# Last head group of a conv, attention and mixture-of-experts kernel: the first image's normalisation, router product and picks one step later

## The chip, the cores and the metric

The kernel runs on the 8 cores of one Trainium2 chip. Each core takes 2 of the 16 images and talks to no other core. The metric is device time in microseconds of the slowest core. All times below are microseconds unless marked ns. Engines: PE (TensorE, matmuls), DVE (VectorE), ACT (ScalarE), POOL (GpSimd), SP (SyncE, which here issues the DMAs).

## The reference

Input x is 16 images of 64 x 32 x 32. Three parts follow each other:

```python
# 1. two binarised 3x3 convolutions with batch norms, + x, clip to [-1, 1]; the result as 1024 tokens of 64
# 2. two depth steps, each: two sparse attentions, then a feed-forward layer
for l in range(DEPTH):
    for j in range(2):
        i = l * 2 + j
        h = layernorm(x, ln_a_g[i], ln_a_b[i])
        x = x + nsa(h, Wq[i], Wk[i], Wv[i], Wg[i], Wo[i])
    h = layernorm(x, ln_f_g[l], ln_f_b[l])
    h = h @ W1[l] + b1[l]
    h = jnp.where(h > 0, h, 0.01 * h)
    x = x + h @ W2[l] + b2[l]
```

nsa has 8 heads of 32. A query attends to block means (blocks of 4 tokens), to its own block and the best other block, and to a window of 2; each of the three is a softmax with a gate, and their sum goes through Wo. 3. The tokens of part 1 and the result of part 2 are added and normalised; a router picks the best 2 of 8 experts for each token, with a softmax over the two logits as weights; each expert is 64 to 256, gelu, 256 to 64.

## The kernel before

The program has three blocks: convolution, attention, experts. A block ends on all engines together: the next one's first instruction starts when the last engine has come to its end. A core's tokens of one image are 8 tiles of 128 x 64.

**Head groups, units, steps.** The attention block walks 16 head groups (GIS = 16: 4 layers x 2 images x 2 groups of 4 heads). A group has 12 units (UNITS = 12): each head in pieces of 4, 2 and 2 tiles. Engines run one loop over steps k = 0 to 11. In step k each engine does its part of unit k and of the units 1, 2 and 3 behind. PE: the scores of unit k (line 1135), for unit k−3 the gather of selected keys and values (L1207), for k−2 the compressed output (L1186) and the first-hit product (L1170), for k−1 the transposed scores (L1149 to L1156). DVE: the maximum of unit k's scores (c_scores, L1364), for which PE waits ahead of the next unit's scores; products and sums with the selected keys of unit k−3 (k_selected L1377, f_scores L1384), for which ACT's copy of the gather (v_sel, L879) has to be there. After the last group three more steps, 12 to 14, finish units 9 to 11.

**The group before.** During group gi, POOL forms the weighted values of group gi−1, tile by tile (v_prod, L450 to L467, two buffers), and DVE sums them up to o_tok (L1458): by the table SUMS tiles 0 to 3 in steps 6 to 9, tiles 4 and 5 in step 10, 6 and 7 in step 11. POOL may write tile j when the sum of tile j−2 is done.

**Pieces.** Small products that belong to no unit (output projection, feed-forward, the next group's keys and queries) are "pieces" on two PSUM banks in turn. A table STEPS gives each the step in which PE does it, at the end of the step; ACT and DVE take its result at the beginning of their next step.

**The first image's router in the last group.** Group 15 belongs to the second image, so the first image's tokens are ready, and its part of the expert block's front is done in this group's steps: `first_image_norm` in three parts on DVE (0: add and mean; 1: centring and square, L89 and L92; 2: variance, L94 and L95), `NORM_AT` says in which steps. POOL turns the variance into a reciprocal deviation (L100, a power). It does so between the values of tiles 3 and 4 of group 14, and goes no further till the variance is there:

```python
if j == PAIR_TILES and gi == GIS - 2:
    deviation(None)
```

`first_image_normed` on DVE multiplies (L105, NORMED_AT). PE transposes the tokens (pieces n0 and n1, L78), ACT and DVE split them into two parts (h_stack, L879 and L1334), PE forms the logits (piece r, L1585). DVE then makes the picks (`route_picks`, 12 small instructions, and the difference of the two logits, L1560 to L1567), ACT the exponential (`margin_exps`, L1025), DVE the weights (`route_weights`, 6 small instructions, L1573 to L1578).

**The end of the block.** After step 14: DVE the softmax inputs of group 15 (L1401 to L1417), PE the output projection of group 14 (o_tok transposed L1088, ACT's copies to o_t, product L1091), DVE its addition to the residual (L1296), the softmax sums (L1426 to L1430) and weights (L1436, L1437), and `fill_rows` (L1551), the last instruction.

Of the kernel before, what the change touches and what calls it, by code (L numbers as in the profile page):

```python
# [40 lines left out]
UNITS = GH * len(UNIT_TILES)  # L41
# [28 lines left out]
def spread(ap, n):  # L70

    return ap.unsqueeze(ap.ndim).to_broadcast(list(ap.shape) + [n])
# [327 lines left out]
def as_jh(t):  # L400

    return t.rearrange("p (j h) -> p j h", h=GH)
# [75 lines left out]
def attention_phase(nc, io, st):  # L478
# [8 lines left out]
    with ctx:  # L487
# [70 lines left out]
        m = {**{n: sem(n) for n in names}, **st.loads}  # L558
# [17 lines left out]

        SOURCES = {"r": ROUTED[0:2], "y": ["o0", "o1"], "U0": ["F0"], "U1": ["F1"], "Y": ["U0", "U1"], "k": NORMED}
        START, TAIL = -1, GIS
        STEPS = {"o0": 0, "o1": 0, "y": 1, "F0": 3, "F1": 3, "U0": 4, "U1": 4, "Y": 5, "n0": 10, "n1": 10, "r": 11}
        STEPS_SAME_H = {"k": 2, "q0": 3, "q1": 4, "t0": 5, "t1": 6, "t2": 6, "t3": 7, "t4": 7, "t5": 8, "t6": 9, "t7": 10}  # L580
        STEPS_NEXT_H = {"h0": 5, "h1": 5, "k": 6, "q0": 7, "q1": 7, "t0": 8, "t1": 8, "t2": 9, "t3": 9, "t4": 10, "t5": 10, "t6": 11, "t7": 11}
        STEPS_AFTER_FFN = {"h0": 7, "h1": 7, "k": 8, "q0": 8, "q1": 9, "t0": 9, "t1": 10, "t2": 10, "t3": 11, "t4": 11, "t5": 12, "t6": 12, "t7": 12}

        CENTRED_AT, FFN_CENTRED_AT = STEPS["y"] + 1, STEPS["Y"] + 1

# [16 lines left out]
        def plan_pieces():  # L602

            plan, count = {}, 0
            for period in range(START, TAIL + 1):
                out, nxt, steps, named = period - 2, period + 1, dict(STEPS), []
                if 0 <= out < GIS:
# [60 lines left out]
        with nc.Block() as block:  # L668
# [209 lines left out]
            def _(act):  # L878
# [107 lines left out]
                def step(gi, k):  # L986

                    for p in at_step(gi, k - 1):
                        piece(p)
                    one, two, three = (behind(gi, k, lag) for lag in (1, 2, 3))  # L990
                    if three:
                        keep_selected(*three, 0)
                    if two:
                        keep_compressed(*two)
                        pick_first(*two)
                    if three:
                        keep_selected(*three, 1)
                    if k < UNITS:
                        max_parts(gi, gi % GROUPS, k)
                    if one:  # L1000
                        probabilities(*one)
                        hot_keys(*one)
                    if k == 4 and gi:
                        softmax_exps(gi - 1, (gi - 1) % GROUPS)
# [17 lines left out]
                def margin_exps():  # L1022

                    act.wait_ge(m["margin_ready"], 1)
                    nc.scalar.activation(st.moe.ratio, st.moe.ratio, ACT.Exp).then_inc(m["ratio_ready"], 1)  # L1025
# [25 lines left out]
                            expert_weights()  # L1051
                for k in range(UNITS, UNITS + 3):
                    step(GIS - 1, k)
                    if k == UNITS + 1:
                        margin_exps()
                for p in PLAN[TAIL]:
                    piece(p)
# [183 lines left out]
            def _(dve):  # L1241
# [143 lines left out]
                                    k_sel[k % 2][:, 0:T, :].rearrange("p t (c d) -> p t c d", d=DH), X_AXIS, ALU.add).then_inc(m["k_sel_ready"], 1)  # L1385


                PICKS_AT, ROUTE_AT = UNITS, UNITS + 2

                NORM_AT, NORMED_AT = [7, 8, 8], 9  # L1390
                SM_FIRST, SM_SECOND, SM_STEPS = 3, 6, 7

                def softmax_inputs(gi, g):
# [26 lines left out]
                def softmax_sums(gi, g):  # L1420

                    chain = Chain(dve, m["c_step"], gi * SM_STEPS, SM_FIRST)
                    ef, ew, ec = exf[g], exw[g], exc[g]
                    dve.wait_ge(m["ex_out"], gi + 1)
                    total = o_cmp[g][:, :, :, DH]
                    chain(tt(as_jh(den[:, 0, :]), as_jh(ec[:, 0, :]), total, ALU.mult))  # L1426
                    v.tensor_reduce(den[:, 1, :], ef[:].rearrange("p j h c -> p (j h) c"), X_AXIS, ALU.add)
                    tt(den[:, 2, :], ew[:, 0, :], ew[:, 1, :], ALU.add)
                    chain(tt(den[:, 0, :], den[:, 0, :], ec[:, 1, :], ALU.add))
                    chain(v.tensor_scalar(den[:, 0, :], den[:, 0, :], TINY, None, ALU.max))  # L1430
                    chain.finish(SM_SECOND)

                def softmax_weights(gi):

                    chain = Chain(dve, m["c_step"], gi * SM_STEPS, SM_SECOND)
                    chain(v.scalar_tensor_tensor(out=gate[:], in0=gate[:], scalar=1.0, in1=den[:], op0=ALU.add, op1=ALU.mult))  # L1436
                    v.reciprocal(den[:], gate[:]).then_inc(m["den_ready"], 1)  # L1437
                    chain.finish(SM_STEPS)
# [93 lines left out]
                route = Chain(dve, m["route_step"], 0)  # L1532
                for k in range(UNITS, UNITS + 3):
                    step(GIS - 1, k)
                    if k == PICKS_AT:
                        route_picks(nc, route, st).then_inc(m["margin_ready"], 1)
                    if k == ROUTE_AT:
                        dve.wait_ge(m["ratio_ready"], 1)
                        route_weights(nc, route, st, 0)
                last, g = GIS - 1, (GIS - 1) % GROUPS  # L1540
                softmax_inputs(last, g)
                for p in PLAN[TAIL]:
                    piece(p)
                softmax_sums(last, g)
                softmax_weights(last)
                fill_rows(nc, st, 0)


def fill_rows(nc, st, k):

    return nc.vector.tensor_copy(st.moe.w_rows[:, :, :, 0:EXPERTS],  # L1551
                                 st.moe.weights[:, k * BLK:(k + 1) * BLK, :].unsqueeze(2).to_broadcast([P, BLK, 2, EXPERTS]))


def route_picks(nc, step, st):

    moe, v = st.moe, nc.vector
    ranks = st.rank[:].unsqueeze(1).to_broadcast([P, TILES, EXPERTS])
    for hit, top in zip(moe.hit, moe.top):
        step(v.tensor_reduce(top, moe.logits, X_AXIS, ALU.max))  # L1560
        step(v.tensor_tensor(hit, moe.logits, spread(top, EXPERTS), ALU.is_equal))
        step(v.tensor_tensor(hit, hit, ranks, ALU.mult))
        step(v.tensor_reduce(moe.best, hit, X_AXIS, ALU.max))
        step(v.tensor_tensor(hit, hit, spread(moe.best, EXPERTS), ALU.is_equal))
        if hit is moe.hit[0]:
            step(v.scalar_tensor_tensor(out=moe.logits, in0=hit, scalar=-3e38, in1=moe.logits, op0=ALU.mult, op1=ALU.add))
    return v.tensor_tensor(moe.ratio, moe.top[1], moe.top[0], ALU.subtract)  # L1567


def route_weights(nc, step, st, b):  # L1570

    moe, v = st.moe, nc.vector
    step(v.tensor_scalar(moe.top[0], moe.ratio, 1.0, None, ALU.add))  # L1573
    step(v.reciprocal(moe.best, moe.top[0]))
    step(v.tensor_tensor(moe.ratio, moe.ratio, moe.best, ALU.mult))
    step(v.tensor_tensor(moe.hit[0], moe.hit[0], spread(moe.best, EXPERTS), ALU.mult))
    step(v.tensor_tensor(moe.hit[1], moe.hit[1], spread(moe.ratio, EXPERTS), ALU.mult))
    step(v.tensor_tensor(moe.weights[:, b * TILES:(b + 1) * TILES, :], moe.hit[0], moe.hit[1], ALU.add))  # L1578
# [642 lines left out]
```

## Time and profile before

| | us |
|---|---|
| median of 3 runs | 1113.49 |
| lowest, highest | 1110.4, 1166.28 |
| profiled execution, time | 1113.31 |
| its slowest core (4), span | 1111.6 |
| PE busy | 1011.8 (91%) |
| DVE busy | 795.9 (72%) |
| ACT busy | 790.1 (71%) |
| POOL busy | 655.6 (59%) |

The span is from the first to the last instruction of a core; the time has some 2 us around it. A busy share is an average over all stages, and says nothing of one of them. The last head group lies at about 902 to 974 us of core 4's span, and the stretch of the change at 938 to 974. In a timeline a row is one instruction, or several alike merged (xN), with its start and its duration; "[0.72 <-DVE o_tok L1458]" at its end means that the engine had been idle for 0.72 and what released it.

### The profile page before, as it was taken

How to read it: one execution, taken by the hardware profiler on the slowest of the kernel's cores; microseconds unless marked ns; L12 is line 12 of the kernel's file. 1: busy time of each engine (PE TensorE's matmuls, PEld its weight loads, DVE VectorE, ACT ScalarE, POOL GpSimd, SP SyncE). 2: the span in 40 equal slices, each digit the busy share in tenths (PEclk: the TensorE clock that was granted, in tenths of full speed). 3: DMA queues.
4: the chain of work that ended last, by engine and by line, in shares of the span. 5: the costliest groups of instructions: out<-in, count | busy, mean ns of one | idle time of the engine just before them, and what ended most of it. 6: DMA issues, size and time to landing. Idle time of an engine off the chain costs nothing. (4 is left out here: it accounts for less than half of the span.)

```text
span 1111.6 us, 22649 instructions; the slowest of 8 cores (1102.5 to 1111.6 us)
## 1 busy us (share of the span) xinstructions
PE 1011.8 (91%) x7548; PEld 879.8 (79%) x7548; DVE 795.9 (72%) x1573; ACT 790.1 (71%) x2524; POOL 655.6 (59%) x802
## 2 busy tenths in 40 slices
PE   5499999999999999899998999999999999849898
PEld 4288888989898989788887899898989888726543
DVE  4444977787778778875786677877887787877754
ACT  3358787969787888577875878788878876614453
POOL 2241585958586857574867558785876776651000
PEclk9679999999999999889997999999999999958999
DMA  3033132204220432012310432042204221000000
GB/s 89 20 85 73 34 79 73 66 15 94 58 53 9 98 76 52 8 40 66 73 34 2 91 89 52 8 99 56 55 20 95 58 54 38 11 20 1 6 5 10
DMA packets 39490, 54.52 MB, mean 49 GB/s; under 512 B 11280, under 2 KB 29136, under 8 KB 39248
## 3 DMA queue, kind: packets, MB, share of 16 engines
q1 hardware_dynamic: 39216, 52.78, 20.4%
q8 instruction: 63, 1.03, 0.4%
q14 instruction: 51, 0.42, 0.1%
q10 hardware_dynamic: 160, 0.30, 0.1%
HBM read 5.85 MB, written 1.05 MB: 6 GB/s over the span
## 5 line engine op out<-in xcount | busy, mean ns | idle before, releaser
L1207 PE MATMUL bank<-kv_part,pick 128*128 128x256 f32 x1536 | 260.6, 307 | 5.7 <-DVE k_selected L1377 4.9
L1207 PEld LDWEIGHTS bank<-kv_part,pick 128*128 128x128 f32 x1536 | 213.2, 196 | 17.3 <-issue 7.2
L1186 PEld LDWEIGHTS bank<-v_block_mean,prob_t 128*128 128x128 f32 x1536 | 190.9, 194 | 6.9 <-issue 3.0
L1186 PE MATMUL bank<-v_block_mean,prob_t 128*128 128x34 f32 x1536 | 194.3, 272 | 1.5 <-ACT prob_t L969 1.5
L1458 DVE TENSOR_REDUCE o_tok<-v_prod 128x128 f32<-128x512 f32 (+2 forms) x120 | 112.9, 948 | 67.3 <-POOL v_prod L467 53.9
L452 POOL TENSOR_TENSOR v_prod<-v_sel,exps 128x512 f32<-128x512 f32 x124 | 131.7, 1062 | 39.6 <-DVE o_tok L1458 20.6
L813 POOL TENSOR_TENSOR v_prod<-tok_queries,tok_keys 128x256 f32<-128x256 f32 (+1 forms) x64 | 101.9, 1603 | 82.3 <-DVE exps L1417 64.3
L1364 DVE TENSOR_REDUCE c_scores<-bank 128x2 f32<-128x512 f32 (+1 forms) x192 | 131.7, 686 | 25.3 <-PE bank L1137 19.9
L1377 DVE TENSOR_TENSOR k_selected<-bank,tok_queries 128x256 f32<-128x256 f32 x256 | 104.4, 418 | 61.0 <-ACT v_sel L879 60.8
L879 ACT ACTIVATE v_sel<-bank 128x256 f32<-128x256 f32 x256 | 103.1, 403 | 53.4 <-PE bank L1207 51.8
L977 ACT ACTIVATE pick<-bank 128x512 fp32r<-128x512 f32 x192 | 118.6, 618 | 8.8 <-PE bank L1172 1.5
L954 ACT ACTIVATE max_part<-c_scores,max_part 128x1 fp32r<-128x1 f32 x512 | 116.2, 286 | 6.2
L969 ACT ACTIVATE prob_t<-bank 128x512 f32<-128x512 f32 x192 | 111.2, 579 | 4.9 <-PE bank L1156 3.0
L1135 PE MATMUL bank<-k_stack,q_stack 128*128 128x128 f32 (+1 forms) x512 | 96.2, 290 | 17.6 <-DVE c_scores L1364 14.5
L1156 PE MATMUL bank<-minus_identity,max_part 128*128 128x128 f32 (+1 forms) x512 | 112.0, 321 | 0.0
L962 ACT ACTIVATE hot_t<-bank 128x512 bf16<-128x512 f32 x192 | 111.8, 582 | 0.0
L1135 PEld LDWEIGHTS bank<-k_stack,q_stack 128*128 128x128 f32 x512 | 80.1, 195 | 30.3 <-issue 16.9
L1384 DVE TENSOR_REDUCE f_scores<-k_selected 128x8 f32<-128x256 f32 (+1 forms) x192 | 97.6, 508 | 6.3
L450 POOL TENSOR_TENSOR v_prod<-tok_values_gates,exps 128x128 f32<-128x128 f32 (+1 forms) x124 | 101.9, 822 | 0.0
L1149 PE MATMUL bank<-q_stack,k_stack 128*128 128x256 f32 (+1 forms) x320 | 95.7, 365 | 0.1
L1156 PE MATMUL bank<-identity_f32r,max_part 128*128 128x128 f32 (+1 forms) x512 | 91.9, 282 | 0.0
L879 ACT ACTIVATE max_part<-c_scores 128x2 fp32r<-128x2 f32 (+1 forms) x192 | 42.5, 221 | 66.8 <-DVE c_scores L1364 66.8
(283 smaller groups left out, 2303.2 us busy)
## 6 DMA issues: line engine op xcount, KB each, us to landing
q_stack<-q_parts SPq DMA_DIRECT2D x256, 128.0 KB, 2.3
k_stack<-k_part SPq DMA_DIRECT2D x256, 32.0 KB, 1.9
prev_keys<-tok_keys SPq DMA_DIRECT2D x32, 63.5 KB
prev_values<-tok_values_gates SPq DMA_DIRECT2D x32, 63.5 KB
w_in<-attn_w SPq DMA_DIRECT2D x4, 396.0 KB, 3.2
q_parts<-moe_w SPq DMA_DIRECT2D x1, 1024.0 KB, 5.3
conv_w_raw<-conv_w SPq DMA_DIRECT2D x2, 288.0 KB, 5.0
tokens_dram<-tokens SPq DMA_DIRECT2D x2, 256.0 KB, 2.0
```

The source lines that it names most:

```text
L452: eng.tensor_tensor(vp[:, :, :, 0:BLK], v_sel[:, j].rearrange("p (h d) c -> p h d c", h=GH), fw[:, :, BLK:].unsqueeze(2).to_broadcast([P, ...
L879: copy = lambda out, in_, **kw: nc.scalar.activation(out, in_, ACT.Copy, **kw)
L954: last = nc.scalar.activation(low[:, j, head:head + 1], c_sc[g][:, 0, j, head:head + 1], ACT.Identity, bias=high[:, j, head:head + 1].bitc ...
L962: nc.scalar.activation(hot_t[k % 2][:], ST[:, :], ACT.Relu, bias=1.0, scale=STEEP).then_inc(m["hot_ready"], 1)
L969: nc.scalar.activation(prob_t[k % 2][:], ST[:, :], ACT.Exp, scale=SCALE).then_inc(m["prob_ready"], 1)
L977: nc.scalar.activation(pick[k % 2][:], FI[:, :], ACT.Relu).then_inc(m["pick_ready"], 1)
L1135: mm(ps[:, i * nk * P:(i + 1) * nk * P], qs[:, head, tile_cols(j)], ks[:, head, 0:nk * P], start=i == 0, stop=False)
L1156: last = mm(by_half[:, :, i * P:(i + 1) * P], part[:, j, head:head + 1].to_broadcast([P, P]), ident[:].unsqueeze(1).to_broadcast([P, nk, P ...
L1186: last = mm(PV[:, i * VW:(i + 1) * VW], prob_t[k % 2][:, tile_cols(f * len(tiles) + i)], vc[g][:, f, head, :], start=f == 0, stop=f == nk - 1)
L1207: last = mm(GA[n % 2][:, t * 2 * GD:(t + 1) * 2 * GD], pick[k % 2][:, tile_cols(f * len(tiles) + j - tiles[0])], cols, start=f == 0 and a ...
L1364: v.tensor_reduce(top, sc, X_AXIS, ALU.max).then_inc(m["max_ready"], 1)
L1458: v.tensor_reduce(o_tok[:, j, :], v_terms[j % 2][:, :, summed(j)], X_AXIS, ALU.add).then_inc(m["o_ready"], 1)
```

## The change

Four edits, all in the attention block and all for the last group:

- Part 2 of the first image's normalisation moves from step 8 to step 9, and the multiplication from step 9 to step 10. Parts 0 and 1 stay in steps 7 and 8.
- Pieces n0 and n1 move from step 10 to step 11, piece r from 11 to 12.
- The picks move from behind step 12 to behind step 13, and the exponential on ACT from behind step 13 to behind step 14.
- The weights move from behind step 14, ahead of the softmax inputs, to between the softmax's sums and its weights.

```diff
--- before.py
+++ after.py
@@ -576,7 +576,7 @@
 
         SOURCES = {"r": ROUTED[0:2], "y": ["o0", "o1"], "U0": ["F0"], "U1": ["F1"], "Y": ["U0", "U1"], "k": NORMED}
         START, TAIL = -1, GIS
-        STEPS = {"o0": 0, "o1": 0, "y": 1, "F0": 3, "F1": 3, "U0": 4, "U1": 4, "Y": 5, "n0": 10, "n1": 10, "r": 11}
+        STEPS = {"o0": 0, "o1": 0, "y": 1, "F0": 3, "F1": 3, "U0": 4, "U1": 4, "Y": 5, "n0": 11, "n1": 11, "r": 12}
         STEPS_SAME_H = {"k": 2, "q0": 3, "q1": 4, "t0": 5, "t1": 6, "t2": 6, "t3": 7, "t4": 7, "t5": 8, "t6": 9, "t7": 10}
         STEPS_NEXT_H = {"h0": 5, "h1": 5, "k": 6, "q0": 7, "q1": 7, "t0": 8, "t1": 8, "t2": 9, "t3": 9, "t4": 10, "t5": 10, "t6": 11, "t7": 11}
         STEPS_AFTER_FFN = {"h0": 7, "h1": 7, "k": 8, "q0": 8, "q1": 9, "t0": 9, "t1": 10, "t2": 10, "t3": 11, "t4": 11, "t5": 12, "t6": 12, "t7": 12}
@@ -1051,7 +1051,7 @@
                             expert_weights()
                 for k in range(UNITS, UNITS + 3):
                     step(GIS - 1, k)
-                    if k == UNITS + 1:
+                    if k == UNITS + 2:
                         margin_exps()
                 for p in PLAN[TAIL]:
                     piece(p)
@@ -1385,9 +1385,9 @@
                                     k_sel[k % 2][:, 0:T, :].rearrange("p t (c d) -> p t c d", d=DH), X_AXIS, ALU.add).then_inc(m["k_sel_ready"], 1)
 
 
-                PICKS_AT, ROUTE_AT = UNITS, UNITS + 2
-
-                NORM_AT, NORMED_AT = [7, 8, 8], 9
+                PICKS_AT = UNITS + 1
+
+                NORM_AT, NORMED_AT = [7, 8, 9], 10
                 SM_FIRST, SM_SECOND, SM_STEPS = 3, 6, 7
 
                 def softmax_inputs(gi, g):
@@ -1534,14 +1534,13 @@
                     step(GIS - 1, k)
                     if k == PICKS_AT:
                         route_picks(nc, route, st).then_inc(m["margin_ready"], 1)
-                    if k == ROUTE_AT:
-                        dve.wait_ge(m["ratio_ready"], 1)
-                        route_weights(nc, route, st, 0)
                 last, g = GIS - 1, (GIS - 1) % GROUPS
                 softmax_inputs(last, g)
                 for p in PLAN[TAIL]:
                     piece(p)
                 softmax_sums(last, g)
+                dve.wait_ge(m["ratio_ready"], 1)
+                route_weights(nc, route, st, 0)
                 softmax_weights(last)
                 fill_rows(nc, st, 0)
 
```

On DVE, around parts 1 and 2 of the normalisation (L89 and L92 are part 1, L94 and L95 part 2; c_scores is the maximum of unit 9, o_tok the sum of tile 3):

```order
 L92 SCALAR_TENSOR_TENSOR ln_normed_attn<-ln_centred_attn 128x512
+L1364 TENSOR_REDUCE c_scores<-bank 128x4
+L1377 TENSOR_TENSOR k_selected<-bank,tok_queries 128x256 x2
+L1384 TENSOR_REDUCE f_scores<-k_selected 128x4x4
+L1458 TENSOR_REDUCE o_tok<-v_prod 128x128
 L94 TENSOR_REDUCE ln_stat_attn<-ln_normed_attn 128x8
 L95 TENSOR_SCALAR ln_var_attn<-ln_stat_attn 128x8
-L1364 TENSOR_REDUCE c_scores<-bank 128x4
-L1377 TENSOR_TENSOR k_selected<-bank,tok_queries 128x256 x2
-L1384 TENSOR_REDUCE f_scores<-k_selected 128x4x4
-L1458 TENSOR_REDUCE o_tok<-v_prod 128x128
```

Step 9's unit work now stands between part 1 and part 2. The multiplication (L105) moves in the same way behind step 10's unit work, with the sums of tiles 4 and 5.

On PE, at the end of step 10 (L78 are the transposes of n0 and n1; the rows with + are step 11's own work, which stood behind them):

```order
 L1156 MATMUL bank<-minus_identity,max_part 128x128 x4
 L1156 MATMUL bank<-identity_f32r,max_part 128x128 x4
+L1135 MATMUL bank<-k_stack,q_stack 128x256 x2
+L1137 MATMUL bank<-mask_half,identity_bf 128x2x128
+L1207 MATMUL bank<-kv_part_1,pick 128x256 x8
+L1186 MATMUL bank<-v_block_mean,prob_t 128x34 x4
+L1170 MATMUL bank<-hot_t,first_hit 128x512
+L1149 MATMUL bank<-q_stack,k_stack 128x256 x2
+L1151 MATMUL bank<-mask_t_half,identity_bf 128x256
+L1156 MATMUL bank<-minus_identity,max_part 128x2x128 x2
+L1156 MATMUL bank<-identity_f32r,max_part 128x2x128 x2
 L78 MATMUL bank<-identity_f,h 64x128 x16
```

The transposes now stand behind step 11's own work, and the router product behind step 12's.

On ACT, at the end of the block, before (L1025 is the exponential of the picks, o_t are the copies for the output projection):

```order
L879 ACTIVATE o_cmp<-bank 128x2x34
L977 ACTIVATE pick<-bank 128x512
L1025 ACTIVATE w_in<-w_in 128x8
L879 ACTIVATE v_sel<-bank 128x2x128
L879 ACTIVATE o_t<-bank 128x256 x4
L1030 ACTIVATE gate_exps<-gate_in 128x8x3x4
L1033 ACTIVATE exps<-exps 128x384
```

and after:

```order
L977 ACTIVATE pick<-bank 128x512
L879 ACTIVATE v_sel<-bank 128x2x128
L1025 ACTIVATE w_in<-w_in 128x8
L879 ACTIVATE o_t<-bank 128x256 x4
L1030 ACTIVATE gate_exps<-gate_in 128x8x3x4
L1033 ACTIVATE exps<-exps 128x384
L1059 ACT_TABLE_LOAD
```

The exponential now stands right ahead of the o_t copies. POOL's order is unchanged.

## Rows read from the trace of the kernel before

**Rows 1.** Spans of the cores: core, us, mean granted clock of TensorE

```profile
core 2: 1109.9 us, clock 0.950
...
core 4: 1111.6 us, clock 0.945
```

**Rows 2.** Timeline of DVE, core 4: start, us, engine, line, operation, out<-in

```profile
944.81 0.69 DVE L94 TENSOR_REDUCE ln_stat_attn<-ln_normed_attn 128x8 f32<-128x512 f32 x1
945.53 0.91 DVE L95 TENSOR_SCALAR ln_var_attn<-ln_stat_attn 128x8 f32<-128x8 f32 x1
...
947.73 0.69 DVE L1384 TENSOR_REDUCE f_scores<-k_selected 128x16 f32<-128x512 f32 x1
948.33 0.81 DVE L1458 TENSOR_REDUCE o_tok<-v_prod 128x128 f32<-128x640 f32 x1
949.06 0.68 DVE L105 TENSOR_TENSOR h<-ln_centred_attn,ln_rstd_attn 128x512 f32<-128x512 f32 x1
```

**Rows 3.** Timeline of ACT, core 4 (in brackets: idle before, releaser)

```profile
946.77 0.39 ACT L879 ACTIVATE v_sel<-bank 128x256 f32<-128x256 f32 x1 [0.26 <-PE bank L1207]
...
966.53 1.21 ACT L879 ACTIVATE o_t<-bank 128x256 f32<-128x256 f32 x4
```

**Rows 4.** Timeline of POOL, core 4

```profile
946.52 1.65 POOL L100 TENSOR_TENSOR ln_rstd_attn<-ln_var_attn,minus_half 128x8 f32<-128x8 f32 x1
948.13 1.05 POOL L452 TENSOR_TENSOR v_prod<-v_sel,exps 128x512 f32<-128x512 f32 x1
...
953.43 1.05 POOL L452 TENSOR_TENSOR v_prod<-v_sel,exps 128x512 f32<-128x512 f32 x1 [0.72 <-DVE o_tok L1458]
...
958.02 4.57 POOL L853 TENSOR_TENSOR kv_part<-q_parts,kv_part 128x2048 fp32r<-128x2048 f32 x1
```

**Rows 5.** Timeline of PE, core 4

```profile
951.94 1.97 PE L78 MATMUL bank<-identity_f,h 128*64 128x128 f32 x32
...
957.12 1.84 PE L1585 MATMUL bank<-router_w_part,h_stack 128*128 128x8 f32 x16
958.82 0.72 PE L1207 MATMUL bank<-kv_part,pick 128*128 128x256 f32 x4
...
961.84 1.12 PE L1207 MATMUL bank<-kv_part,pick 128*128 128x256 f32 x8
...
967.89 1.97 PE L1091 MATMUL bank<-w_o,o_t 128*128 128x64 f32 x16 [0.96 <-ACT o_t L879]
```

**Rows 6.** Timeline of DVE, core 4, up to the end of the block

```profile
954.38 1.30 DVE L1334 TENSOR_TENSOR h_stack<-bank,h_stack 64x512 fp32r<-64x512 f32 x2
...
957.23 2.47 DVE L1458 TENSOR_REDUCE o_tok<-v_prod 128x128 f32<-128x1024 f32 x2
...
962.68 0.21 DVE L1560 TENSOR_REDUCE w_in<-w_in 128x8 f32<-128x64 f32 x1
...
965.59 0.42 DVE L1377 TENSOR_TENSOR k_selected<-bank,tok_queries 128x256 f32<-128x256 f32 x1
...
967.31 0.16 DVE L1573 TENSOR_SCALAR w_in<-w_in 128x8 f32<-128x8 f32 x1
...
968.75 0.11 DVE L1401 MEMSET f_scores<- 1x64 f32 x1
...
970.80 0.68 DVE L1296 TENSOR_TENSOR x_residual<-x_residual,bank 128x512 f32<-128x512 f32 x1
...
973.81 0.13 DVE L1551 COPY weights_to_rows<-router_weights 128x64 f32<-128x64 f32 x1
```

**Rows 7.** Line 95, core 4: count, ns min/median/max, starts

```profile
L95 DVE TENSOR_SCALAR ln_var_attn<-ln_stat_attn x11: 170/172/910, 120.6 to 945.5; 128x8 f32<-128x8 f32 x11
```

**Rows 8.** Stretches, core 4: busy us of PE, PEld, DVE, ACT, POOL, then PEclk

```profile
941.30:948.10 6.80, 6.80 (x31) 6.34 (x32) 6.63 (x11) 4.05 (x14) 6.62 (x6) 0.50 0.00 0
948.10:964.80 16.70, 16.06 (x150) 14.81 (x149) 13.72 (x28) 12.75 (x31) 14.72 (x16) 1.00 0.06 18
```

**Rows 9.** Timeline of PE, core 2

```profile
940.91 0.50 PE L1135 MATMUL bank<-k_stack,q_stack 128*128 128x256 f32 x2 [1.88 <-DVE c_scores L1364]
```

## The prediction

> **What bounds the kernel now.** I read the spans of the cores first, then the timelines of the four engines around the end of the last head group, then the granted clock there. The profiled execution took 1113.31 us; its slowest core, core 4, spans 1111.6 [rows 1], so 1.7 lie outside. That time stands 0.2 below the median of 1113.49. All times below are core 4's unless another is named. No one engine bounds this stretch. In each step TensorE (PE) does a chain of matmuls, VectorE (DVE) the maxima, products and sums, ScalarE (ACT) the copies, and GpSimd (POOL) the weighted values. Up to 962 PE runs nearly without a gap. From 962 to 974 DVE is the bound: its rows follow each other from the picks at 962.68 to the copy that ends at 973.94 [rows 6], and the next block of the program starts behind it.
>
> **The change part by part.** It adds and removes no instruction. Everything is order, so each term is a wait.
>
> *Variance one step later.* Before, the last part of the normalisation follows its centring: the reduction starts at 944.81, the variance 0.72 later at 945.53, and is there at 946.44 [rows 2]. POOL takes it at 946.52 for the power, and only then forms the values of tile 4, at 948.13 [rows 4]. After, the maxima, two products, one reduction and one o_tok sum stand ahead of it. The maxima start at 944.8, but the second product waits for its copy by ACT, which ends at 946.77 + 0.39 = 947.16 [rows 3]. From there: product 0.42 (as at 965.59) [rows 6], reduction 0.60 (947.73 to 948.33), sum 0.73 (948.33 to 949.06) [rows 2], reduction of the variance 0.72, variance 0.17 [rows 7]: ready at 949.8, 3.4 later. POOL has had its earlier work done since 946.5 and stands still.
>
> The variance row took 0.91 in this place where the median of its eleven is 0.172 [rows 7]; I use 0.17 for after, since POOL will then be idle. With 0.91 the term is 4.1. The Trainium skill (SBUF — State Buffer, Who interferes with whom) says that such a DVE instruction and a GpSimd one can lock each other out of a shared port for a whole instruction; by that rule the 0.91 is a wait for POOL's sum and 0.17 is right, which gives 3.4 rather than 4.1.
>
> *POOL's products and the normalised tokens.* Power and tile 4 shift by 3.4. Tile 5 was done at 953.43 − 0.72 = 952.7, since tile 6 then waited 0.72 [rows 4]; after it is done at 956.1. In the changed order DVE has the sums of tiles 4 and 5 ahead of the normalised tokens. The second takes about 1.1 (half of the pair's 2.47, less for fewer terms) [rows 6], and the tokens 0.68 [rows 2]: tokens ready at 957.9. Before, they were ready at 949.74 and cost nobody a wait.
>
> *PE.* Step 10 ends at 951.94 in both kernels: its maxima come early enough, at about 950.5 (949.8 and one reduction of 0.68). Before, 32 transposes of 1.97 stand there; after, step 11 goes on at once. Its own work took from 953.9 to the router product at 957.12 [rows 5], 3.2, so it ends at 955.15. Then PE waits for the tokens, 2.75. Transposes end at 959.85, step 12's own work (958.82 to 961.84, 3.0 [rows 5]) at 962.9.
>
> *Router product.* POOL's tiles 6 and 7 took 953.43 to 958.02, 4.6 [rows 4], after from 956.1 to 960.7, since the wait of 0.72 is gone. Its last sum on DVE takes 1.3, the two stack corrections 1.30 [rows 6]: 963.3. PE starts the router product there, 0.4 late, takes 1.7 (957.12 to 958.82) and ends at 965.0.
>
> *Tail.* PE's gather behind it takes 1.12 [rows 5], the copy 0.39; product and reduction 0.86 (two such pairs are 1.72, 965.59 to 967.31 [rows 6]): 967.4. Picks 2.91 (962.68 to 965.59): 970.3. Second pair 0.86: 971.2. Softmax inputs 2.05 (968.75 to 970.80): 973.2. Meanwhile ACT: the exponential of the picks now stands in front of the o_t copies and waits for the picks, so the copies start at about 970.65 instead of 966.53, take 1.21 [rows 3], and the 16 output matmuls of 1.97 [rows 5] end at 974.0. DVE adds them: a wait of 0.8 that was not there. From that addition to the end 3.14 (970.80 to 973.94), and the routing weights now within it, 1.44 (967.31 to 968.75) [rows 6]: 978.6. Moving the weights behind the sums gains nothing, since DVE has no hole there: the exponentials of the softmax were done by the time DVE had added the output. Against 973.94 the block ends 4.7 later. What follows starts from that end and is untouched.
>
> *The clock.* PE ran at 0.50 (1.2 of 2.4 GHz) from 941.3 to 948.1, where it had just come out of a wait for maxima, and at 1.00 from there to 964.8, almost without a gap [rows 8]. The new wait of 2.75 can bring such a stretch back. Bounds: 0 if it doesn't, and half of 6.8 = 3.4 if one of that length comes with PE on the path throughout. I take 1.0, as only parts of that stretch have PE on the path.
>
> Sum: 1113.3 + 4.7 + 1.0 = **1119.0 us**; its own range, by the clock's bounds and 1.5 for the sizes, is 1116 to 1122.
>
> **The rivals.**
> *Gain at the maxima (faster).* On core 2 PE waited 1.88 at 940.91 for exactly the maxima that the change brings forward [rows 9], by 0.72 + 0.91 = 1.6. There the wait shrinks to 0.3, and a stretch at half clock may come half as short, 1.7 more. If POOL's lateness is covered: 1113.3 − 3.3 = 1110.0. For it: core 2 spans 1109.9, nearly the slowest [rows 1]. Against: core 4's PE had no such wait, and POOL's wait arises on every core. It decides if the tokens reach PE less than 1.6 late. Chance 0.18.
> *Nothing reaches the end.* DVE and POOL have enough slack before 962 and the shifts are hidden: 1113 ± 1. Against it: behind the router product no row of DVE has slack. Chance 0.12.
> *Half clock to the end.* The wait of 2.75 and the short ones behind it keep PE at 1.2 GHz through both steps 12 and 13: 1118.0 + 3.4, and up to 3.4 more if a second stretch follows; 1122 to 1124. Chance 0.20. The Trainium skill (TensorE: Matmul & The Clock Gate, What's actually happening) says that half rate is the default and that activity releases it; by that rule this case comes true wherever the wait is long, and the 1.00 in [rows 8] after gapless work agrees.
> *The forecast*: 0.50.
>
> **How the numbers follow.** The time is that of the forecast. Eight in ten: down to 1111, which leaves out most of the gain's case (0.12), and up to 1124, which leaves 0.05 of the half-clock case out. 2% is 22 us, about what a measurement of this kernel can tell from no change; no case reaches it, only several together. So within 2% 0.97, slower 0.02, faster 0.01.
>
> **What would show it.** POOL waits about 3.4 for the variance ahead of its power; PE waits 2 to 3 ahead of the 32 transposes; tokens come behind the sums of tiles 4 and 5; PE has no gap ahead of the scores of step 10 on any core; ACT's exponential waits for the picks, then the output addition on DVE waits 0.5 to 1; from the end of the router product to the end of the block 13.6 instead of 15.1 (973.94 − 958.82), since one step less stands between them. I am wrong if POOL's wait is under 1, if PE reaches the transposes after the tokens are there, or if the block ends at its old distance from the centring (973.94 − 944.81 = 29.1; I expect 33.8, or more at half clock).

## The result, and the profile after

| | before | after |
|---|---|---|
| median, 20 runs each | 1112.65 | 1116.62 |
| lowest, highest | 1108.0, 1166.28 | 1112.8, 1121.86 |
| profiled execution, time | 1113.31 | 1115.25 |
| its slowest core, span | 1111.6 (core 4) | 1113.5 (core 6) |
| mean stretch over the 8 cores | 37.2 | 42.0 |

The ratio is 1.0039, 95% interval 1.0025 to 1.0054: 4.3 us slower, within 2%. A few runs, before's 1166.28 among them, fell in a slower state of the chip, in which the cores of one die run longer at a lower clock, and are left out of the ratios, mean spans and clocks below.

Two measures serve below. The **stretch** runs on DVE from the start of the first image's addition (L1445) to the start of the block's last copy (L1551 before, L1550 after); before, on core 4, 973.81 − 938.38 = 35.4. The **mean span** is the mean of the eight cores' spans over the runs of a kernel, with its standard error: 1109.9 ± 0.2 for after. It is set against the four series of before that were run beside the experiments (1105.1 to 1105.5, together 1105.4 ± 0.1), as its own 20 runs of before have no spans of single cores: +4.5. The mean span averages over what the clock does in single executions, which the time of the slowest core does not.

Spans and granted clock of the cores after, answering to [rows 1]:

```profile
core 2: 1109.7 us, clock 0.952
...
core 6: 1113.5 us, clock 0.943
```

DVE of core 6 after, up to the normalised tokens, answering to [rows 2], and below it line 95, answering to [rows 7]. The addition starts at 935.35 here and at 938.38 on core 4 before: take 3.0 from a time of before.

```profile
945.83 0.68 DVE L94 TENSOR_REDUCE ln_stat_attn<-ln_normed_attn 128x8 f32<-128x512 f32 x1
946.54 0.17 DVE L95 TENSOR_SCALAR ln_var_attn<-ln_stat_attn 128x8 f32<-128x8 f32 x1
...
950.59 1.09 DVE L1458 TENSOR_REDUCE o_tok<-v_prod 128x128 f32<-128x896 f32 x1 [1.38 <-POOL v_prod L450]
952.54 1.09 DVE L1458 TENSOR_REDUCE o_tok<-v_prod 128x128 f32<-128x896 f32 x1 [0.86 <-POOL v_prod L450]
953.54 1.30 DVE L105 TENSOR_TENSOR h<-ln_centred_attn,ln_rstd_attn 128x512 f32<-128x512 f32 x1
```

```profile
L95 DVE TENSOR_SCALAR ln_var_attn<-ln_stat_attn x11: 170/171/415, 118.6 to 946.5; 128x8 f32<-128x8 f32 x11
```

The variance took 0.17, with POOL standing still, and was ready at 946.7. POOL had waited 3.41 for it (answering to [rows 4]):

```profile
946.79 1.65 POOL L100 TENSOR_TENSOR ln_rstd_attn<-ln_var_attn,minus_half 128x8 f32<-128x8 f32 x1 [3.41 <-DVE ln_var_attn L95]
...
957.46 4.55 POOL L853 TENSOR_TENSOR kv_part<-q_parts,kv_part 128x2048 fp32r<-128x2048 f32 x1
```

PE of core 6, answering to [rows 5], waited 2.76 for the tokens:

```profile
954.99 3.27 PE L78 MATMUL bank<-identity_f,h 128*64 128x128 f32 x32 [2.76 <-DVE h L105]
...
961.51 1.85 PE L1584 MATMUL bank<-router_w_part,h_stack 128*128 128x8 f32 x16
...
970.13 1.97 PE L1091 MATMUL bank<-w_o,o_t 128*128 128x64 f32 x16 [1.79 <-ACT o_t L879]
```

In the tail of core 6, and of cores 3 to 5, ACT's exponential waits for the picks with the o_t copies behind it ([rows 3]), then DVE waits 0.51 for the product ([rows 6]). On cores 0, 1, 2 and 7 the exponential waits for nothing: half clock behind the router product has held PE up, and DVE's wait of 0.98 to 2.71 comes from that. Core 6:

```profile
968.68 0.21 ACT L1025 ACTIVATE w_in<-w_in 128x8 f32<-128x8 f32 x1 [0.80 <-DVE w_in L1566]
968.80 1.19 ACT L879 ACTIVATE o_t<-bank 128x256 f32<-128x256 f32 x4
```

```profile
965.66 0.21 DVE L1559 TENSOR_REDUCE w_in<-w_in 128x8 f32<-128x64 f32 x1
...
972.13 0.69 DVE L1296 TENSOR_TENSOR x_residual<-x_residual,bank 128x512 f32<-128x512 f32 x1 [0.51 <-PE bank L1091]
...
974.19 0.17 DVE L1572 TENSOR_SCALAR w_in<-w_in 128x8 f32<-128x8 f32 x1
...
976.57 0.13 DVE L1550 COPY weights_to_rows<-router_weights 128x64 f32<-128x64 f32 x1
```

The granted clock (busy PE, PEld, DVE, ACT, POOL, then PEclk), answering to [rows 8]. Core 6: the transposes, then from the router product to the block's end:

```profile
954.99:958.26 3.27, 3.27 (x33) 2.94 (x33) 3.03 (x5) 2.14 (x6) 3.27 (x5) 0.57 0.00 0
961.51:976.57 15.06, 8.11 (x68) 7.37 (x66) 11.12 (x47) 6.27 (x15) 1.45 (x2) 0.87 0.07 18
```

Core 0, from its router product to the end of the output product, where core 6 ran at 1.00:

```profile
954.60:967.00 12.40, 10.87 (x66) 9.73 (x66) 7.69 (x34) 4.86 (x14) 2.44 (x2) 0.72 0.08 22
```

So the cores fall into two kinds. On 3, 4, 5 and 6 the clock fell to half (1.2 GHz) at the transposes, which took 3.27 to 3.56, and the tail ran at 1.00: stretch 41.2 to 41.4. On 0, 1, 2 and 7 the transposes took 1.97 to 2.58, and the clock fell behind the router product (on core 7 at the transposes as well): 41.6, 42.7, 41.7 and 44.4.

The two kinds differ in PE's wait ahead of the transposes. In after, e3 and e4 together (one execution of each) it was 1.78 to 2.36 on eight cores, and the transposes took 1.97; it was 2.46 to 3.09 on the other sixteen, and they took 2.6 to 3.6.

On core 2 the wait of [rows 9] is gone, as on core 1:

```profile
939.98 0.63 PE L1135 MATMUL bank<-k_stack,q_stack 128*128 128x256 f32 x2
```

Cores 1 and 2 had the longest stretches before, 40.8 each, with PE at half clock around that wait; they lost only 1.9 and 0.9. Core 4 lost 5.8 (35.4 to 41.2).

### The profile page after: what moved, and what is told of

The parts are those of the page before. It is cut to its first block and busy times, and to the rows that moved or that the text cites. A ratio compares the mean times of both kernels' runs of the same rounds, so it can differ in the third digit from the quotient of the medians.

```text
span 1113.5 us, 22554 instructions; the slowest of 8 cores (1107.2 to 1113.5 us)
## 1 busy us (share of the span) xinstructions
PE 1004.7 (90%) x7452; PEld 876.3 (79%) x7548; DVE 795.7 (71%) x1573; ACT 789.7 (71%) x2524; POOL 655.3 (59%) x802
```

## Experiments

All in one table; stretches come from one profiled execution of each, as the mean of its cores (shortest to longest). "Span" is the mean span less that of the kernel before measured beside it (for after, that of all four series of before).

| kernel | stretch | span, us | clock, mean | ratio of times, 95% |
|---|---|---|---|---|
| before | 37.2 (35.3–40.8) | 0 | 0.9508 | 1 |
| after | 42.0 (41.2–44.4) | +4.5 ± 0.3 | 0.9491 | 1.0039, 1.0025–1.0054 |
| e1 | 41.6 (41.0–42.7) | +3.5 ± 0.4 | 0.9482 | 1.0016, 1.0001–1.0031 |
| e2 | 40.9 (37.9–42.2) | +2.9 ± 0.4 | 0.9482 | 1.0005, 0.9986–1.0025 |
| e3 | 40.8 (39.2–43.0) | +4.7 ± 0.5 | 0.9494 | 1.0029, 1.0012–1.0045 |
| e4 | 41.3 (38.8–45.4) | +4.3 ± 0.5 | 0.9502 | 1.0028, 1.0013–1.0044 |
| e5 | 38.0 (36.7–41.1) | +1.6 ± 0.6 | 0.9510 | 1.0004, 0.9979–1.0029 |
| e6 | 40.2 (38.4–43.4) | +3.1 ± 0.6 | 0.9495 | 1.0028, 1.0000–1.0056 |
| e7 | see below | +0.5 ± 0.5 | 0.9510 | 1.0009, 0.9987–1.0030 |
| e8 | 43.7 (40.9–45.1) | one run | one run | 1121.5 us, one run |
| e9 | 40.6 (39.6–41.3) | one run | one run | 1118.3 us, one run |
| e10 | 39.7 (37.8–40.8) | +3.4 ± 0.5 | 0.9482 | 1.0013, 0.9988–1.0038 |
| e11 | 38.1 (36.3–39.9) | +2.4 ± 0.4 | 0.9505 | 1.0012, 0.9987–1.0036 |
| e12 | 36.7 (36.0–38.5) | +1.3 ± 0.5 | 0.9506 | 1.0006, 0.9986–1.0026 |

The times of the slowest core tell only after, e3 and e4 from before with any ease; spans and rows carry the rest. The clock's standard error is 0.0002 to 0.0003 for before and 0.0003 to 0.0007 for the others. The four series of before lie at 0.9508 (beside e1 to e4), 0.9503 (e5 to e8), 0.9508 (e9 to e11) and 0.9507 (e12). A mean 0.0026 lower over 1109 us, as of e1 and e2, is 0.0026 · 1109 / 0.5 = 5.8 us more per core at half rate.

**e1: the variance back in step 8** (after otherwise).

```diff
-NORM_AT, NORMED_AT = [7, 8, 9], 10
+NORM_AT, NORMED_AT = [7, 8, 8], 10
```

> The changed kernel with part 2 of the normalisation back in step 8; all else of the change stays. The measure is the stretch from the start of the first image's addition (L1445) to the start of the block's last copy on DVE: a mean over the 8 cores of 37.2 us in the kernel before and 42.0 in the changed one. Theory 1 (POOL's wait for the variance pushes tiles 4 and 5, and with them the tokens and PE): POOL doesn't wait ahead of its power, PE doesn't wait ahead of the 32 transposes, and the loss in the stretch falls from 4.8 to 1 to 2, about 3 us faster than the changed kernel. Theory 2 (the cost lies in the router's chain being one step later, POOL's wait is covered): PE's wait ahead of the transposes stays over 2 and the stretch at 41 or more.

POOL's wait and PE's ahead of the transposes went to 0 on all cores, and the router product started 22.9 to 23.1 after the addition instead of 24.5 to 26.4. But the stretch fell by only 0.3, to 41.6 where 38.2 to 39.2 was expected: the waits went as theory 1 has it, and the time did not. PE of core 4, and its clock from the router product to 965:

```profile
945.59 1.97 PE L78 MATMUL bank<-identity_f,h 128*64 128x128 f32 x32
...
951.71 2.27 PE L1584 MATMUL bank<-router_w_part,h_stack 128*128 128x8 f32 x16 [1.03 <-DVE h_stack L1334]
```

```profile
951.71:965.00 13.29, 11.76 (x58) 10.70 (x58) 7.69 (x34) 3.96 (x13) 2.44 (x2) 0.55 0.08 21
```

All eight cores show this stretch at half clock, behind a wait of 1.0 for h_stack, and DVE then waits up to 2.7 for the output product. Taking the 3.4 of POOL away moved the half-clock stretch of cores 3 to 6 to the tail and bought 1.0 ± 0.5 in the mean span.

**e2: POOL's power behind tile 5**, so that the late variance keeps nothing waiting.

```diff
-if j == PAIR_TILES and gi == GIS - 2:
+if j == PAIR_TILES + 2 and gi == GIS - 2:
```

> The changed kernel with POOL's power two tiles later, behind the products of tile 5; DVE, PE and ACT keep the changed order. Theory 1: tiles 4 and 5 are ready about 3.4 earlier, POOL waits nowhere for the variance, the tokens are ready some 3 to 4 earlier and PE waits under 1 ahead of the transposes; stretch 38 to 39.5. A variant of theory 1 in which the late variance itself holds the tokens up (DVE's order) and not the products behind it would keep PE's wait over 2. Theory 2: stretch at 41 or more.

POOL's wait is gone here too. Six cores took 41.0 to 42.2, two took 38.0 and 37.9, where 38 to 39.5 was expected, and nearly all of the difference is the clock. From the router product to the end of the output product, first core 0 (stretch 38.0), then core 3 (41.9):

```profile
957.83:968.50 10.67, 8.18 (x66) 7.45 (x66) 7.59 (x34) 3.77 (x12) 2.46 (x2) 1.00 0.08 26
```

```profile
950.90:964.70 13.80, 12.27 (x62) 11.21 (x62) 7.68 (x34) 5.26 (x14) 2.45 (x2) 0.56 0.08 20
```

It is the same work: core 3 has the last 4 of the 66 instructions behind 964.7. The router product came after a wait of 0.97 on core 0 and of 0.57 on core 3, so the longer wait is not what brought the clock down here. At full clock the change without POOL's wait costs 38.0 − 35.4 = 2.6; with the half-clock stretch 6.5. POOL's wait costs 41.3 − 38.0 = 3.3 on cores whose tail is at full clock, of which 1.3 to 1.6 are the transposes at half clock. After has that; e2 mostly has the half clock in the tail instead.

**e3: the weights ahead of the softmax inputs again. e4: the exponential behind the o_t copies.**

```diff
--- e3
+dve.wait_ge(m["ratio_ready"], 1)
+route_weights(nc, route, st, 0)
 softmax_inputs(last, g)
...
 softmax_sums(last, g)
-dve.wait_ge(m["ratio_ready"], 1)
-route_weights(nc, route, st, 0)
--- e4
-                    if k == UNITS + 2:
-                        margin_exps()
                 for p in PLAN[TAIL]:
                     piece(p)
+                margin_exps()
```

> The changed kernel with the routing weights back ahead of the softmax inputs. The changed kernel's DVE waits for the output product (its copies stand behind the exponential). Theory 1: the weights, 1.44 us, fill that wait, so the stretch gets shorter by the wait of 0.8, up to the 1.4 that the weights take. Rival (the weights belong behind the sums, where they hide a wait for the exponentials): the stretch gets 0.5 to 1.4 longer.

> The changed kernel with the exponential of the picks behind the o_t copies on ACT. Theory 1: the copies no longer wait for the picks, the output product ends about 0.8 or more sooner, and DVE's addition no longer waits: stretch 0.8 shorter. Rival (the copies wait for PE's transposes anyway): the stretch stays within 0.2 of the changed kernel's.

Compare cores alike up to the router product and at full clock behind it (POOL waits 3.52 or 3.53, router product 26.3 in): cores 3 and 5 of after took 41.4, cores 1 and 7 of e3 40.6, core 2 of e4 40.8. In both the output addition's wait of 0.5 is 0. In e3 the weights fill it; in e4 the copies come early. So on a tail at full clock the place of the weights costs 0.8 and that of the exponential 0.6, both near the 0.8 expected. The mean spans (+4.7 and +4.3 against +4.5) do not show it: what the clock does on each core is larger.

**e5: the kernel before with the edits of the tail alone** (picks, exponential, weights; normalisation and pieces as before).

```diff
-PICKS_AT, ROUTE_AT = UNITS, UNITS + 2
+PICKS_AT = UNITS + 1
...
-                    if k == UNITS + 1:
+                    if k == UNITS + 2:
                         margin_exps()
```

> The kernel before with the tail of the change alone: picks and exponential one step later, weights behind the softmax's sums; normalisation, transposes and router product stay where they were. Theory 1: only the output product comes later (its copies wait for the exponential), so the stretch from the first image's addition to the block's last copy grows by 0.5 to 0.8 over the kernel before on cores of the same clock, mean 37.7 to 38, and no new stretch at half clock. Rival (the tail is what brings the half clock to the end of the block): a mean of 40 or more.

The stretch at full clock went from 35.4 to 36.7 (cores 1, 3, 4 and 6), +1.3 where 0.5 to 0.8 was expected, the mean span up 1.6 ± 0.6. The clock fell soon behind the router product on cores 2 and 7 (41.1 and 40.6). PE and DVE of core 4 show the two waits of after, now with router product and transposes where they were. The 0.5 not foreseen is a third wait: between steps 12 and 13, where the picks used to stand, DVE now waits 0.66 for the gathered values.

```profile
965.20 1.97 PE L1091 MATMUL bank<-w_o,o_t 128*128 128x64 f32 x16 [1.75 <-ACT o_t L879]
```

```profile
959.94 0.43 DVE L1377 TENSOR_TENSOR k_selected<-bank,tok_queries 128x256 f32<-128x256 f32 x1 [0.66 <-ACT v_sel L879]
...
967.20 0.69 DVE L1296 TENSOR_TENSOR x_residual<-x_residual,bank 128x512 f32<-128x512 f32 x1 [0.50 <-PE bank L1091]
```

**e6: e1 with five matmuls of 512 columns ahead of the router product. e8: after with twelve ahead of the transposes. e9: e6 with five more behind the router product.** Their results are overwritten or unused. The edit of e6, beside e1's; e8 has the same loop with range(12) for the piece n0:

```diff
 pe.wait_ge(m[f"aux_free{p.bank}"], p.n + 1)
+if p.kind == "r":
+    for i in range(5):
+        mm(ps[:, :], st.ident_r[:], qs[:, 0, 0:CHUNK], start=True, stop=True)
```

> The changed kernel with part 2 in step 8 (experiment e1), and 5 matmuls of 128 x 512 whose result is overwritten, put on PE in the wait of 1.0 ahead of the router product. In e1 all 8 cores had a stretch at 1.2 GHz that began 1 to 2 us behind that wait and the mean stretch was 41.6 though no other wait was left. Theory (the lull around the router product brings the clock down, and that is most of what e1 still loses): the clock stays at 1.00 up to the output product on most cores, stretch 37.5 to 39. Rival (the clock isn't what it costs, or the filler doesn't hold it): 41 or more.

> The changed kernel with 12 matmuls of 128 x 512, whose result is overwritten, in PE's wait ahead of the 32 transposes. If that wait is what brings the clock down on the cores whose transposes took 3.3 to 3.6 instead of 1.97, the transposes take 1.97 on all cores and the router product starts 1.3 sooner there; whether the stretch gets shorter depends on whether half clock then comes behind the router product, as in e1. If the wait isn't the cause, some cores still show 3.3 to 3.6.

> Experiment e6 (part 2 in step 8, 5 filler matmuls of 128 x 512 ahead of the router product) with 5 more right behind the router product, into the other bank. In e6 the clock stayed at 1.00 to the output product on 4 cores (stretch 38.4 on three of them) and fell behind the router product on 3 (41.0 to 41.7). Theory (it is the router product and the thin work beside it that bring the clock down): with filler on both sides it stays up on 7 or 8 cores, and all of them show 38.4 plus up to 1.1 for the filler behind it, 38.4 to 39.6. Rival (the fall comes from elsewhere in steps 12 to 14): three or more cores at 41 or over.

e6 turns e1's wait of 1.0 into work, changes nothing else on the path, and splits the cores. Cores 0 to 3 kept full clock up to the output product and took 38.4 to 39.1; cores 4, 6 and 7 fell to half and took 41.0 to 41.7; core 5 took 43.4, with a longer stretch at half clock that begins ahead of its transposes, as on cores 1 and 2 of before. Core 2, then core 4, each from its router product to behind its output product:

```profile
958.15:969.00 10.85, 8.05 (x66) 7.36 (x65) 7.37 (x34) 3.86 (x12) 2.03 (x2) 1.00 0.05 19
```

```profile
960.69:974.00 13.31, 11.57 (x66) 10.53 (x65) 7.28 (x34) 5.30 (x13) 2.01 (x2) 0.64 0.05 17
```

The 38.4 is e2's 38.0 and 0.4 of filler that the wait did not cover. In e8 the filler fills PE's 2.76, and the transposes then run at full clock on every core, as they should if that wait is what brings the clock down there. The router product starts 0.9 to 1.3 sooner on cores 3 to 6, where 1.3 was expected. The clock falls behind the router product instead, which had come after a wait of 0.54 (core 4):

```profile
957.68:959.65 1.97, 1.97 (x34) 1.80 (x33) 1.94 (x4) 1.35 (x5) 1.97 (x3) 1.00 0.00 0
963.31:983.00 19.69, 13.65 (x66) 12.40 (x66) 11.57 (x49) 5.87 (x15) 2.44 (x2) 0.54 0.04 13
```

Its mean stretch is 1.7 longer than after's, in one execution. In e9 all eight cores kept full clock from the transposes till about 33 us after the addition, as the theory has it. But the second five matmuls lie on the path, and on seven cores the output product fell in part to half clock (2.5 to 3.45 instead of 1.97): the output addition came at 35.2 to 36.8, where e6's undisturbed cores had it at 34.0, and the stretch was 39.6 to 41.3 where 38.4 to 39.6 was expected. The clock can thus be held by work, at a price near what it saves.

**e10: e2 and e3 together. e11: e10 with four matmuls ahead of the router product.**

> The changed kernel with POOL's power behind the products of tile 5 (e2) and the routing weights back ahead of the softmax inputs (e3). If the two mends add up: on cores at full clock the stretch of 38.0 of e2 loses the 0.5 that DVE still waits for the output product, 37.5; on cores at half clock behind the router product 42 loses 1.4, 40.6; mean 39 to 40. If they don't add, the mean stays at e2's 40.9.

> e10 with 4 filler matmuls of 128 x 512 in the wait ahead of the router product. If the clock stays up on more cores than in e10: 37.5 to 38 there, mean 38 to 39, within 1 us of the kernel before in time. If the filler doesn't hold it: mean 39 to 40 as e10, and up to 0.3 more for the filler.

e10's stretches are near what was expected (mean 39.7; 37.8 and 38.3 on the two cores with the output product at full clock), but its mean span is e2's (+3.4 ± 0.5 against +2.9 ± 0.4). e11 brought it to +2.4 ± 0.4 and the mean clock from 0.9482 to 0.9505; five of its cores took 36.3 to 37.7, three 39.8. It has the lowest mean span of the arrangements with the router product in the later step, though not clear of e2's, and is still behind the kernel before.

**e7 and e12: can the kernel before be bettered at the places that the trace shows?** e7 puts the normalisation's parts ahead of the o_tok sums in steps 6, 7 and 8, and POOL's power one tile earlier. e12 moves the picks between DVE's two selected products of step 12, into a wait of 1.20 for v_sel.

```diff
--- e7
-if j == PAIR_TILES and gi == GIS - 2:
+if j == PAIR_TILES - 1 and gi == GIS - 2:
...
-NORM_AT, NORMED_AT = [7, 8, 8], 9
+NORM_AT, NORMED_AT = [6, 7, 8], 9
...
--- e12
 selected_products(*three, 0)
+if gi == GIS - 1 and k == PICKS_AT:
+    route_picks(nc, route, st).then_inc(m["margin_ready"], 1)
 selected_products(*three, 1)
```

> The kernel before with the three parts of the normalisation in steps 6, 7 and 8 and the multiplication in step 9, each ahead of the step's o_tok sum, where DVE waits for POOL, and POOL's power one tile earlier. If DVE's lateness with the maxima is what makes PE wait (1.8 on every core, 1.88 more on two), those waits go, the first stretch at half clock goes with them, and the mean stretch falls from 37.2 to 33 to 35; the kernel is 2 to 4 us faster than before. If POOL's products bound the stretch, PE's waits go but the stretch stays at 35 to 37.

> The kernel before with one move: the picks go from the step behind them into the place between DVE's two selected products, where DVE of the kernel before waits 1.20 us for the second gathered values [rows 7]; nothing else of the change is in it. In the picks' place lie 1.7 us of DVE's work. If that wait is idle time on the path, the stretch from the start of the first image's addition to the block's last copy falls from 35.4 us to about 34.2 on the cores at full clock, its mean over the cores from 37.2 to about 36, and the time by up to 1.2 us (0.1%), which five rounds can hardly tell from nothing. Rival: the second product starts as late as it did, or TensorE takes a half-clock stretch behind the router product in this arrangement as in the changed ones; then the stretch stays at 35.4 or goes to 38 on the cores that show it, and the time is the same or up to 2 us longer.

e7 gained nothing, where 2 to 4 us was expected. Its addition starts earlier, so I measured from the residual addition ahead of it instead: 46.5 against 46.4. PE's waits for maxima are still there (core 1: 1.07 and 1.72, against 0.6 and 1.8 in the kernel before):

```profile
927.28 0.50 PE L1135 MATMUL bank<-k_stack,q_stack 128*128 128x256 f32 x2 [1.07 <-DVE c_scores L1364]
932.44 1.03 PE L1135 MATMUL bank<-k_stack,q_stack 128*128 128x128 f32 x4 [1.72 <-DVE c_scores L1364]
```

On all eight cores two of the moved instructions took longer in their new places: line 87 1.07 to 1.12 instead of 0.37, line 89 1.59 instead of 0.85. Together that is 1.5 us more on DVE ahead of maxima that PE waits for. Line 87 of core 1 ends with a POOL instruction that began just before it, as in e12 below:

```profile
924.74 1.09 DVE L87 TENSOR_SCALAR ln_mean_attn<-ln_stat_attn 128x8 f32<-128x8 f32 x1
```

```profile
924.71 1.10 POOL L467 TENSOR_TENSOR v_prod<-v_prod 128x384 f32<-128x384 f32 x1
```

For e12 the wait of 1.20 that its expectation speaks of is this row of DVE, core 4 of before; [rows 7] does not show it:

```profile
961.62 0.42 DVE L1377 TENSOR_TENSOR k_selected<-bank,tok_queries 128x256 f32<-128x256 f32 x1 [1.20 <-ACT v_sel L879]
```

e12's six cores at full clock took 36.0 to 36.2, 0.5 to 0.8 longer than 35.4, where 34.2 was expected. On cores 2 and 4 the clock fell soon behind the router product (38.4 and 38.5). DVE of core 3, and POOL beside it:

```profile
953.13 0.42 DVE L1377 TENSOR_TENSOR k_selected<-bank,tok_queries 128x256 f32<-128x256 f32 x1 [0.17 <-ACT v_sel L879]
953.48 0.21 DVE L1560 TENSOR_REDUCE w_in<-w_in 128x8 f32<-128x64 f32 x1
953.72 2.09 DVE L1561 TENSOR_TENSOR w_in<-w_in 128x64 f32<-128x64 f32 x1
955.85 0.23 DVE L1562 TENSOR_TENSOR w_in<-w_in,expert_rank 128x64 f32<-128x64 f32 x1
```

```profile
951.16 4.57 POOL L853 TENSOR_TENSOR kv_part<-q_parts,kv_part 128x2048 fp32r<-128x2048 f32 x1
955.79 0.95 POOL L874 MEMSET q_stack<- 64x1024 f32 x1
```

The picks' second instruction takes 0.23 in its old place and 2.09 here (1.34 to 2.09 over the eight cores). It ends at 955.81, just when POOL's conversion gives way to its memset. The products before it read one operand from PSUM (bank) and the reduction has one input; neither was held up. The Trainium skill (SBUF — State Buffer, Who interferes with whom) says that a DVE instruction with two inputs in SBUF contends with a GpSimd instruction that reads SBUF, and not with one that only writes it; these rows agree. With one instruction held, the picks end 1.9 later than their own work, and PE waits 1.51 for the second product. The hole of 1.20 would not have held the 2.91 of the picks in any case; it was to save its own length, and 1.86 of holding less 1.20 is 0.66, most of the 0.8 that core 3 lost.

## Why the prediction was right or wrong, point by point

The time (1116.6, with 1119.0 forecast) lies in the range and within the forecast's own 1116 to 1122. The forecast was 5.7 us over the 1113.3 that it started from; measured are 4.3. In the steps, on core 6 with before's times shifted by 3.0:

- *Variance 3.4 later, POOL waits for it.* Right: 3.41, and 3.4 to 3.5 on cores 3 to 6. On cores 0, 1, 2 and 7 it was 2.1 to 2.9. POOL was done 8.0 after the addition on every core, but the variance started at 9.9 to 10.7 there and at 11.2 to 11.3 on cores 3 to 6: DVE had waited less for the gathered values of step 9 (0 to 0.78, against 1.24 to 1.35).
- *0.17 and not 0.91 for line 95.* Right, with POOL idle, on all eight cores, which agrees with the rule that was weighed there. In e2, with POOL at work beside it, the same instruction took 0.53 to 0.58.
- *Tile 5 done at 956.1, tokens at 957.9.* Tokens: 954.84 + 3.03 = 957.87, but by two misses that cancel. The sum of tile 5 began at 952.54 + 3.03 = 955.57, 0.5 earlier; the multiplication took 1.30 instead of 0.68. It now runs beside POOL's values, with both inputs in SBUF. I weighed the shared port for the row that lost its neighbour, and not for the row that gained one. The number is right by luck.
- *PE waits 2.75 ahead of the transposes.* Right: 2.76.
- *Transposes 1.97, router product at 963.3, 0.4 late.* Right on cores 0 to 2 (24.5 to 24.7 after the addition; 24.9 forecast; wait 0.45). On cores 3 to 6 the transposes took 3.3 to 3.6 and it started at 26.2 to 26.3, on core 7 they took 2.58 and it started at 26.4, all without a wait.
- *From the router product's end to the block's 13.6.* On core 6 PE's next row starts at 963.22 and the block ends at 976.57 + 0.13 = 976.70: 13.5. On core 0, partly at half clock, 971.66 − 956.38 = 15.3.
- *Exponential waits for the picks, output addition 0.8 late.* Right on cores 3 to 6, with 0.51. On the others the exponential waits for nothing; DVE still waits 0.98 to 2.71, but for an output product that half clock delays.
- *Moving the weights behind the sums gains nothing.* It costs: they would have filled the new wait (e3, 0.8 at full clock). The prediction had that wait of 0.8 in its own sum, and still said that DVE has no hole for the weights.
- *No gap ahead of step 10's scores on any core.* Wrong on core 7, where 0.35 is left; right on the others.
- *The sum, 4.7 and 1.0 for the clock.* For core 4 it measured 41.25 − 35.43 = 5.8, close to 5.7: by the transposes, 3.32 instead of 1.97, 1.35 is the clock and 4.5 the order. The part that failed is that core 4 was made to stand for all cores. Cores 0, 1 and 2 had a half-clock stretch on the path before, and the change cost them 0.9 to 3.1, while core 7 lost 8.7; over eight cores it is 4.8 in the stretch, 4.5 in the mean span.
- *The clock term, 1.0 within 0 and 3.4.* On cores 3 to 6 both size and place held: 1.3 to 1.6, at the transposes, right behind the wait of 2.75. On the other four the half clock lay behind the router product, a place that the sum does not have. The wait is not its only cause either: e1 and e2 have no wait ahead of the transposes and show more half clock, behind the router product, on eight and on six cores, worth 3.9 (e2, 41.9 against 38.0).

Of the rivals, the *gain at the maxima* has its mechanism: the 1.88 is gone on cores 1 and 2. It never decides, since the tokens come 2.1 to 3.1 late, above its point of 1.6. *Nothing reaches the end* is refuted by +4.5 ± 0.3. *Half clock to the end* came true on cores 1 and 7 after, and on six of e1's: clock 0.5 from the router product to the block's end. The rule weighed there (TensorE: Matmul & The Clock Gate, What's actually happening, in the Trainium skill), that activity releases the clock, agrees with e6's four cores at 1.00 where all of e1's fell. Three of e6's cores fell all the same. And behind waits of 2.1 to 2.3 the transposes of cores 0 to 2 took 1.97, so a long wait did not bring half clock to the end everywhere, as the rival had it.

Where the time went, on cores with a tail at full clock: 35.4 before; 36.7 with the tail's edits (e5, +1.3); 38.0 with normalisation and router product one step later as well (two cores of e2, +1.3, a difference between two kernels and not a run of its own); 41.3 with POOL's wait for the variance (after, +3.3, transposes at half clock included). Over all cores and runs e2 and after differ by only 1.6 ± 0.5, since e2 pays in the clock part of what it saves in the wait.

Open: what sets on which cores the clock falls behind the router product. A wait ahead of it went with more falls, and no fall needed one. In one execution of each kernel the clock fell soon behind it on all 8 cores of e1 and 6 of e2, which have waits of 0.5 to 1.1; on 3 of e6, where filler takes the wait's place; and, with no wait, on 1 core of the kernel before, 2 of e5 and 2 of e12. This is core 0 of before, without a gap on PE:

```profile
949.80:956.00 6.20, 6.20 (x30) 5.83 (x30) 2.79 (x9) 2.41 (x6) 4.04 (x2) 0.51 0.01 3
```

Cores with the same rows up to the router product, as in e6, differ in it, and no run here separates them. Nothing that was run beats the kernel before.

## What to carry to other kernels

Moving a small step later on one engine costs what the next engine in order has queued behind it: here a variance of 0.17 us, 3.4 later, held up POOL's weighted values and by them PE. Price each moved instruction by its new neighbours, in both directions, above all on DVE beside POOL. A wait that is taken away pays in full only if PE's clock keeps up behind it, so compare cores at the same clock first, and then the mean over all cores and runs.

## What the runs showed that I had not expected

- The clock falls behind the router product (16 matmuls of 8 columns) although PE is busy: in e1 clock 0.55 at 11.76 busy of 13.29, after no more than a wait of 1.0, and on core 0 of before 0.51 at 6.20 busy of 6.20, after none.
- Filler that keeps the transposes at 1.00 (e8, one execution) doesn't remove the half-clock stretch; on cores 3 to 6 it comes later and is longer.
- One instruction of 0.23 us took 2.09 beside a POOL instruction of 4.57 (e12), and ended with it. A hole on DVE beside POOL is not free time.
- A mean granted clock over the runs (0.9508 against 0.9482) tells before and e2 apart, which the time of the slowest core does not (ratio 1.0005, 0.9986 to 1.0025).
